# Row gather from a token table for the first experts, and the second layer's keys and values made inside its attention

### Which function is being tuned?

```python
x = x + _L0_xattn_ref(_layernorm(x, axis=-1), ctx_1024, ctx_1024, mask_BxSxS2_bf0, ...)   # 16 heads, causal
x = x + _L0_ffn_ref(_layernorm(x, axis=-1), ...)      # 16 experts 256 -> 512 -> 256, two per token
x = x + _L1_xattn_ref(_layernorm(x, axis=-1), ctx_1024, ctx_1024, ...)   # 16 heads, biases on q, k, v
x = x + _L1_ffn_ref(_layernorm(x, axis=-1), ...)      # 7 routed experts, two per token, and a shared one
```

```python
logits = jnp.einsum('sbd,de->sbe', x, Wg) + bg + bias
vals, idx = jax.lax.top_k(logits, TOP_K)
w = jax.nn.softmax(vals - jnp.max(vals, axis=-1, keepdims=True), axis=-1)
cw = jnp.einsum('sbk,sbke->sbe', w, jax.nn.one_hot(idx, NUM_EXPERTS, dtype=x.dtype))
h = jax.nn.relu(jnp.einsum('sbd,edh->esbh', x, W1) + b1[:, None, None, :])
y = jnp.einsum('esbh,ehd->esbd', h, W2) + b2[:, None, None, :]
out = jnp.einsum('esbd,sbe->sbd', y, cw)
```

### Which lines change?

The first routing no longer fills slots by scatter. It stores the normalised rows once, in token order, and loads the first experts' biases. At the start of the first experts' block VectorE splits each slot into block and lane and makes, for each of 32 groups of 128 picks, two masks (lane by 128, and block by 47 times the token's number); 32 accumulated matmuls add them up to a table that holds the token of every lane of every block. GpSimd then gathers the rows of each block by that table; lanes that no pick fills hold token 0. There are 47 blocks in place of 48, and ScalarE issues the stores that GpSimd issued. The loops of both routing blocks are unrolled and write their rows directly, without a copy on GpSimd. The block for the second layer's keys and values is gone: the second attention makes them as the first does, the first two sequences' ahead of its queries, the rest inside the batches, with the value bias added on GpSimd. The zero fill of the first experts' row table is gone.

```diff
-NB0 = 2 * T // P + E0
+NB0 = (2 * T + E0 * (P - 1)) // P
...
-def keys_block(nc, m, W, parts_dram, ctxT, vals, scatter):
-
-    ctx = ExitStack()
...
-            for c in range(2):
-                for t in range(NT):
-                    if c * NT + t >= 2:
-                        pool.wait_ge(slots_filled[t % 2], 16 * ((c * NT + t) // 2))
-                    pool.indirect_dma_start(to, bass.IndirectOffsetOnAxis(ap=m["slot"][:, c, t:t + 1], axis=0),
-                                            rows[:, t, :], None, bounds_check=to.shape[0] - 1,
-                                            oob_is_err=False).then_inc(slots_filled[t % 2], 16)
...
-    KINDS = (1, 0) if ctxT is not None else (0,)
+    KINDS = (1, 0)
...
+            if ye is not None:
+                for f in range(FEED):
+                    store_and_load(f, 0, 1)
                     load_context(f + FEED)
-                elif f == 0:
-                    load_stack(sp, ks, 1, parts_dram, 1, 1, stacks_loaded[1])
+                for f in range(FEED):
+                    store_and_load(f, 1, 0)
...
-                    last = pool.tensor_copy(v[:, n % 2, t, :, 0:DK], vals[:, n * TPB + t])
+                    to = v[:, n % 2, t, :, 0:DK]
+                    if biased:
+                        last = pool.tensor_tensor(to, vals[:, n * TPB + t], bvb[:].rearrange("p (h d) -> p h d", h=H), ALU.add)
+                    else:
+                        last = pool.tensor_copy(to, vals[:, n * TPB + t])
...
-            prepare(0, 1, 1)
-            if 1 in KINDS:
+            if ye is not None:
+                split(dve, 0, 1)
+                prepare(0, 1, 1)
+                prepare(1, 1, 2)
+                split(dve, 1, 1)
+            else:
+                prepare(0, 1, 1)
                 split(dve, 0, 1)
                 prepare(1, NORM - 1, 2)
-            else:
-                prepare(1, 1, 2)
             split(dve, 0, 0)
...
+            if ye is not None:
+                prepare(NORM - 1, 1, 3)
+            else:
                 split(dve, 1, 1)
-            else:
-                prepare(NORM - 1, 1, 3)
...
+            if ye is not None:
+                act.wait_ge(wk_loaded, 32)
+                for f in range(FEED):
+                    take_whole(f, f, 1)
+                    take_values(f)
...
+            pe.wait_ge(wk_loaded, 16 * (1 + biased))
+            if ye is not None:
+                for f in range(FEED):
                     for c in range(DC):
                         make_keys(f, f, 0, c)
+                    if f == 0:
+                        pe.wait_ge(wv_loaded, 16)
+                    for t in range(TPB):
+                        make_values(f, f, t)
+            for f in range(FEED):
+                if ye is None:
+                    for c in range(DC):
+                        make_keys(f, f, 0, c)
+                else:
+                    pe.wait_ge(v_taken, f + 1)
...
+            if biases:
+                b1, b2, b_loaded = biases
+                sp.dma_start(b1[:], a["b1"]).then_inc(b_loaded, 16)
+                sp.dma_start(b2[:].rearrange("p e d -> p (e d)"), a["b2"].rearrange("e d -> (e d)").partition_broadcast(P)).then_inc(b_loaded, 16)
+                for n in range(B):
+                    sp.wait_ge(h_ready, n + 1)
+                    sp.dma_start(rows[n * S:(n + 1) * S, :].rearrange("(t p) d -> p t d", p=P),
+                                 hall[:, n * TPB:(n + 1) * TPB]).then_inc(rows_stored, 16)
+                sp.wait_ge(rows_stored, 16 * B)
...
-                    pool.tensor_copy(hall[:, bass.ds((2 * i + j) * TPB, TPB), :], hs[:, j]).then_inc(kept_copy[j], 1)
...
+            for n in range(B):
+                for t in range(TPB):
+                    k = n * TPB + t
+                    last = dve.tensor_scalar(hn[:, n, t, :] if capped else hall[:, k], m["xres"][:, k], m["mv"][:, k:k + 1, 0], m["rstd"][:, k:k + 1],
+                                             ALU.subtract, ALU.mult)
...
-                dve.tensor_copy(m["slot"][:].rearrange("p c t -> p (c t)"), pos[:])
+                dve.tensor_copy(m["place"][:], pos[:])
...
+            def load(i, j):
+
+                n = RING * i + j
+                e = sp.value_load(m["block_expert"][0:1, bass.ds(n, 1)], min_val=0, max_val=E0 - 1)
+                sp.wait_ge(y_made, free(n))
+                sp.dma_start(w[:, j], a["W_0"][bass.ds(e, 1)].rearrange("a p f -> p (a f)")).then_inc(w_loaded[j], 16)
+
+            with sp.Fori(0, ROUNDS) as i:
                 for j in range(RING):
-                    n = RING * i + j
-                    e = sp.value_load(m["block_expert"][0:1, bass.ds(n, 1)], min_val=0, max_val=E0 - 1)
-
-                    sp.wait_ge(turned, free(n))
-                    sp.dma_start(x[:, j], xe[bass.ds(n * P, P), :]).then_inc(x_loaded[j], 16)
-
-                    sp.wait_ge(y_made, free(n))
-                    sp.dma_start(w[:, j], a["W_0"][bass.ds(e, 1)].rearrange("a p f -> p (a f)")).then_inc(w_loaded[j], 16)
+                    load(i, j)
...
-            def store(i, j):
-
-                n = RING * i + j
-                pool.wait_ge(y_ready, ready(n, 2))
-                pool.dma_start(ye[bass.ds(n * P, P), :], y[:, j]).then_inc(y_stored[j], 16)
...
+            pool.wait_ge(owners_ready, 1)
+            for n in range(NB0):
+                pool.wait_ge(turned, free(n))
+                pool.indirect_dma_start(x[:, n % RING], None, rows, bass.IndirectOffsetOnAxis(ap=owner[:, n:n + 1], axis=0)).then_inc(x_loaded[n % RING], 16)
...
+            def store(i, j):
+
+                n = RING * i + j
+                act.wait_ge(y_ready, ready(n, 2))
+                act.dma_start(ye[bass.ds(n * P, P), :], y[:, j]).then_inc(y_stored[j], 16)
+
+            hide(0, 0)
+            hide(0, 1)
+            with act.Fori(0, ROUNDS) as i:
                 for j in range(RING):
-                    n = RING * i + j
-                    e = act.value_load(m["block_expert"][0:1, bass.ds(n, 1)], min_val=0, max_val=E0 - 1)
-                    act.wait_ge(hid_made, ready(n, MADE))
-
-                    act.wait_ge(y_made, free(n) + Y_MADE - 2)
-                    for f in range(FC0):
-                        last = act.activation(hid[:, j % 2, f, :], ps[:, HB + j % 2, f * P:(f + 1) * P], ACT.Relu,
-                                              bias=b1[:, bass.ds(e, 1), f])
-                    last.then_inc(hid_ready, 1)
+                    hide(*at(i, j + 2))
+                    store(i, j)
...
+            place = m["place"]
+            dve.tensor_scalar(shifted[:], place[:], -(P - 1) / 2, 1.0 / P, ALU.add, ALU.mult)
+            dve.drain()
+            dve.tensor_scalar(blk[:], shifted[:], ROUNDER, None, ALU.add)
+            dve.drain()
+            dve.tensor_scalar(blk[:], blk[:], ROUNDER, None, ALU.subtract)
+            dve.drain()
+            dve.scalar_tensor_tensor(out=lane[:], in0=blk[:], scalar=-float(P), in1=place[:], op0=ALU.mult, op1=ALU.add)
+            dve.drain()
+            for k in range(2 * NT):
+                dve.tensor_scalar(in_lane[:, k], m["count"][:], lane[:, k:k + 1], None, ALU.is_equal)
+                last = dve.tensor_scalar(in_block[:, k], m["count"][:, 0:NB0], blk[:, k:k + 1], m["token"][:, k % NT:k % NT + 1],
+                                         ALU.is_equal, ALU.mult)
+                if k % MARKS == MARKS - 1:
+                    last.then_inc(marks_ready, 1)
+            dve.wait_ge(owners_made, 1)
+            dve.tensor_copy(owner[:], ps[:, OB, 0:NB0]).then_inc(owners_ready, 1)
...
+            for k in range(2 * NT):
+                if k % MARKS == 0:
+                    pe.wait_ge(marks_ready, k // MARKS + 1)
+                last = pe.matmul(ps[:, OB, 0:NB0], in_lane[:, k], in_block[:, k], start=k == 0, stop=k == 2 * NT - 1)
+            last.then_inc(owners_made, 1)
...
-        xe0 = nc.dram_tensor("rows0", (ROWS0, D), F32, kind="Internal").ap()
+        rows0 = nc.dram_tensor("rows0", (T, D), F32, kind="Internal").ap()
...
-            attend_block(nc, m, 0, W[0], parts[0], vals, (xe0, xe1), x=a["x"], ctxT=a["ctxT"], masks=a["masks"], constants=True)
+            attend_block(nc, m, 0, W[0], parts[0], vals, (xe1,), a["ctxT"], x=a["x"], masks=a["masks"], constants=True)
+        with nc.sbuf_tensor("b1", [P, E0, FC0], F32) as b1, nc.sbuf_tensor("b2", [P, E0, D], F32) as b2:
+            with signals(nc, m["resting"]) as signal:
+                b_loaded = signal("b_loaded")
+                with nc.sbuf_tensor("hall_0", [P, NT, D], F32) as hall:
+                    route_block(nc, m, 0, E0, a, hall, biases=(b1, b2, b_loaded), rows=rows0)
+                experts0_block(nc, m, a, rows0, ye0, b1, b2, b_loaded)
         with nc.sbuf_tensor("vals_1", [P, NT, H, DK], F32) as vals:
-            with nc.sbuf_tensor("hall_0", [P, NT, D], F32) as hall:
-                route_block(nc, m, 0, E0, a, hall)
-
```

(167 more changed lines are left out.)

257 lines of the change are left out of this document (75 added, 182 removed).

### What does the profiler show before the change?

One profiled execution on the slowest core, in us unless ns is written; L12 is line 12 of the kernel. 1 busy time (PEld: TensorE's weight loads), 2 busy tenths in 40 slices (PEclk: granted clock), 3 DMA queues, 4 the chain that ended last, 5 costly groups with the idle time before them and its releaser, 6 DMA issues. The chain is left out here.

```text
span 1389.3 us, 26425 instructions
## 1 busy us (share of the span) xinstructions
PE 1157.5 (83%) x8532; PEld 1010.5 (73%) x8532; DVE 702.9 (51%) x1546; ACT 588.9 (42%) x1194; POOL 351.9 (25%) x497
## 2 busy tenths in 40 slices
PE   5999987644599999247789856999999999999997
PEld 4787865633588888124545545999999999999997
DVE  6655554443122221255677856545555555555556
ACT  2666754111122222125577822434444444444432
POOL 5546540144011111446343012520000000000152
PEclk9999998578699999558899975999999999999999
DMA  7765760044799997363556321112322322322132
GB/s 190 151 194 146 195 215 2 0 134 154 281 330 320 331 330 277 95 136 66 80 84 86 59 99 46 68 60 78 102 77 93 105 84 80 112 79 82 49 88 88
DMA packets 88919, 182.24 MB, mean 131 GB/s; under 512 B 11747, under 2 KB 58525, under 8 KB 82448
## 3 DMA queue, kind: packets, MB, share of 16 engines
q1 hardware_dynamic: 76528, 141.40, 36.7%
q0 software_dynamic: 12320, 39.94, 8.5%
HBM read 134.29 MB, written 47.72 MB: 131 GB/s over the span
## 5 line engine op out<-in xcount | busy, mean ns | idle before, releaser
L2071 PE MATMUL e_ps<-xT_e,wp_e 128*128 128x384 f32 (+1 forms) x1344 | 245.1, 331 | 4.0 <-DVE wp_e L1945 4.0
L2071 PEld LDWEIGHTS e_ps<-xT_e,wp_e 128*128 128x128 f32 x1344 | 221.7, 188 | 5.4 <-issue 4.1
L725 DVE TENSOR_REDUCE att_ps<-att_ps 128x2 f32<-128x512 f32 (+1 forms) x224 | 154.8, 696 | 122.7 <-PE att_ps L1057 66.7
L970 ACT ACTIVATE probs<-att_ps 128x384 f32<-128x384 f32 (+1 forms) x256 | 129.9, 544 | 47.4 <-PE att_ps L1089 31.2
L1903 ACT ACTIVATE act_a_e<-e_ps 128x256 f32<-128x256 f32 (+2 forms) x176 | 77.8, 442 | 160.4 <-PE e_ps L2071 154.2
L2001 DVE TENSOR_TENSOR hid_e<-act_a_e,e_ps 128x256 f32<-128x256 f32 (+2 forms) x176 | 87.0, 494 | 115.8 <-ACT act_a_e L1903 99.1
L2088 PE MATMUL e_ps<-wp_e,hidp_e 128*128 128x256 f32 (+1 forms) x1008 | 138.3, 281 | 2.9 <-DVE xres L1961 1.2
L1907 ACT ACTIVATE hidp_e<-hid_e 128x256 fp32r<-128x256 f32 (+2 forms) x176 | 83.8, 476 | 126.9 <-DVE hid_e L2001 120.4
L2003 DVE TENSOR_TENSOR hidp_e<-hid_e,hidp_e 128x256 fp32r<-128x256 f32 (+2 forms) x176 | 87.9, 499 | 95.4 <-ACT hidp_e L1907 91.5
L2088 PEld LDWEIGHTS e_ps<-wp_e,hidp_e 128*128 128x128 f32 (+1 forms) x1008 | 130.5, 183 | 4.9 <-issue 4.1
L1055 PE MATMUL att_ps<-ks,qs 96*128 96x256 bf16 (+1 forms) x512 | 107.7, 279 | 31.3 <-DMA qs<-parts 21.3
(11 more groups left out here) (209 smaller groups left out, 1918.6 us busy)
## 6 DMA issues: line engine op xcount, KB each, us to landing
w_e<-in_W SPq DMA_DIRECT2D x48, 1024.0 KB, 7.7
w_e<-in_W SPq DMA_DIRECT2D x57, 384.0 KB, 3.0
ks<-parts SPq DMA_DIRECT2D x96, 128.0 KB, 4.3
qs<-parts SPq DMA_DIRECT2D x96, 128.0 KB, 7.4
parts<-cut SPq DMA_DIRECT2D x24, 384.0 KB, 3.0
rows<-zeros POOLq DMA_DIRECT2D x8, 768.0 KB, 7.3
x_e<-rows SPq DMA_DIRECT2D x48, 128.0 KB, 6.8
done<-y_e POOLq DMA_DIRECT2D x48, 128.0 KB, 6.5
```

Of the source, the lines that this page charges most:

```text
L725: dve.tensor_reduce(tops_at(at[3])[:, qt, x0:x0 + heads], src, AX.X, ALU.max).then_inc(reduced, 1)
L970: act.activation(probs[:, g % 2, x0, 0:WIDE], ps[:, TB + x0 % RING, 0:WIDE], ACT.Exp, scale=DK ** -0.5).then_inc(exped, 1)
L2071: last = pe.matmul(ps[:, bank + u % 2, 0:n], weights(lot, c, pw)[:, (b * DC + d) * P:(b * DC + d + 1) * P], xT[:, px, d, t0:t0 + n], start ...
```

### How long did it take before?

| what | value |
|---|---|
| time, median of 3 runs | 1388.95 us (1388.15 to 1389.63) |
| profiled execution: its time | 1391.05 us |
| its span | 1389.3 us |
| TensorE matmuls busy | 1157.5 us (83%) |
| TensorE weight loads busy | 1010.5 us (73%) |
| VectorE busy | 702.9 us (51%) |
| ScalarE busy | 588.9 us (42%) |
| GpSimd busy | 351.9 us (25%) |
| moved by DMA | 182.24 MB, 131 GB/s over the span |

### What happened to the run time?

Faster: a run takes 4.2% less time than it did.

| | median, us | lowest to highest | runs |
|---|---|---|---|
| before | 1389.29 | 1388.15 to 1390.31 | 4 |
| after | 1331.20 | 1329.94 to 1331.71 | 4 |

The ratio is 0.9581, with a 95% interval of 0.9564 to 0.9597: 58 us less.

A forecast was written before the change was run, and what follows sets the result against it. TensorE was taken not to set the pace between first routing and experts, where scatters and idle engines did. From 1389 us: 48 (barrier), 4 (blocks), 3 (routings) off, 8 (batches), 4 (start) added: 1346 us, range 1331 to 1363.

The forecast's parts named there:

- The price of the table: Between routing and first experts: masks, sums, first gather and first turn take 28 us, 16 of them for 64 masks.
- 47 blocks instead of 48: First experts: a block costs about 4 us with TensorE full, so 47 in place of 48 save 4 us.
- its case against the change: Second attention's six batches grow 8 us each, gathers delay experts 0.3 us a block; about 1400 us, slower at 0.04.
- the forecast charged 8 us: Second attention's batches: keys' and values' matmuls, 2 us a batch for six sequences, charged 8 us in all.
- the splits and the round trip: Start of the second attention: two splits on VectorE and the keys' round trip cost 4 us.
- The routings: Both routing blocks: losing a copy and loop waits saves 3 us.
- the sum of 1346: Whole kernel: the forecast time in us, 1389 - 48 - 4 - 3 + 8 + 4.
- the barrier's term: Between first routing and first experts: some 76 us taken out, the experts' matmuls 28 us after routing, 48 us earlier.

### Why was the prediction right, and which terms were off?

**The main cause of the outcome: two chains that held the first experts up are both gone.** Before the change, 82.7 us passed from the routing's last sums of slots to the first expert matmul; after it 28.0, which is 54.7 of the 59.3 us that the two profiled executions differ by. The forecast put a gain of 48 us there. Its reading was right that everything between routing and experts was a barrier to TensorE and not work of it: 32 scatters one after another (59.1 us of issuing), with the keys' matmuls and their transfers beside them. The experiments show that each chain alone is nearly enough to keep the barrier. With the token table in place of the scatters, but the keys' block left in front of it, 75.3 us passed there; with the keys moved alone, and the scatters and the zero fill left in place, 69.6. In the whole time the two kernels took 1367.1 and 1374.3 us, where the kernel before took 1387.8 beside them: gains of 20.7 and 13.5 us, together 34.2, while both at once gained 58. The other 24 us come from the barrier, where 7.4 and 13.1 us stand against 54.7. Before, the two chains ran side by side, so that the stage kept the length of whichever was left. With the table alone, though, it was made behind the keys' block and not beside it. No run tried it beside, so how short the stage gets with the keys' block in it is not shown.

**The price of the table was a little too high.** The forecast allowed 28 us from the end of routing to the first expert matmul, 16 of them for 64 masks. The masks took 13 us (280.0 to 293): 277 ns for 128 columns, as estimated, and 300 for 47, where 200 had been estimated, but one began before the other had ended, so that 64 took less than the sum of their times. TensorE's sums of masks, at half clock, were done 2 to 3 us later. With the routing's end taken as before, 6.4 us after its last sums, the whole was 21.6 us.

**47 blocks instead of 48 saved nothing; the forecast had 4 us.** It priced a block by TensorE's matmuls, at about 4 us (its two terms make 4.0 without the transposes it names), and put no cost of the gather into its sum; a cost of 0.3 us a block stood only in its case against the change. The stage went from 193.2 us for 48 blocks, 4.02 each, to 193.6 for 47. With the same 47 blocks loaded straight, in a kernel that kept the scatters, it took 185.0 us: DMA at 334 GB/s against 313 with the gather, and TensorE's wait for weights at 3.7 us against 10.2. So the step that failed is the gather at no cost: it took 0.18 us a block, some 8 us in all (6 to 10 by the other kernels with the gather, which took 191.0 to 195.4 us). The rows were early; the weights beside them came late. Of the 8.2 us by which straight loads beat the kernel before, one block is 4.0; the rest came with other edits, such as the stores from ScalarE, and no run separates it.

**The second attention's batches became shorter, where the forecast charged 8 us.** First to last score matmul went from 195.6 to 190.3 us. The forecast had the work too small: it took 8 matmuls of 0.24 us, 2 us a batch, but that is the time of one of the two records of a float32 matmul, and the keys and values take 4.1 us a batch (12.4 in three). It had the effect wrong as well. The 5.3 us have three parts. The first two batches became 4.0 us shorter (64.0 to 60.0). There the longer start had let the gathers get further: the last one was issued 21.5 us after the first score matmul, before 30.6; that this is the reason is not shown. The third to fifth became 4.0 us shorter (74.8 to 70.8). The last three became 2.7 us longer (56.8 to 59.5); the granted clock was at 1.00 there before as well, and 4.4 us of matmul time that came in cost 2.7.

In the middle part, taken over three steady batches, TensorE's busy time grew only from 61.2 to 65.3 us and the granted clock rose from 0.93 to 1.00. Before, TensorE stood still for up to 2.3 us at a time on VectorE's row maxima (18.1 us in the whole attention, 7.4 after), and between its two levels of 1.2 and 2.4 GHz the clock went to the lower one for 3.4 us in each of these batches, behind such a halt. This is what the Trainium skill, in TensorE: Matmul & The Clock Gate, section "What's actually happening", puts as "the default state is throttled, and activity releases the throttle"; the trace agrees. Filler matmuls in the same places, with no work on other engines, raised the clock to 1.00 without the keys too: 24.3 us a batch became 23.75 in the two best batches, about half of the 1.2 us a batch that the change gained there. Other batches became longer with them, and the way from first to last score matmul went from 195.4 to 198.9 us. So a clock that pays for added work is shown for the steady batches alone, and the runs don't separate what gave the rest.

**Its start became longer, by 13.9 us instead of 4.** From the first gather of expert results to the first score matmul 51.3 us pass, 37.4 before. The timeline of the queue on SyncE after the change (start, length, what):

```profile
528.66 0.38 SPq L139 DMA_DIRECT2D parts<-cut  x1
531.44 2.65 SPq L146 DMA_DIRECT2D ks<-parts  x6
534.14 0.42 SPq L395 DMA_DIRECT2D cst<-in_ctxT  x1
534.61 0.47 SPq L139 DMA_DIRECT2D parts<-cut  x1
541.89 2.65 SPq L146 DMA_DIRECT2D qs<-parts  x6
```

The same of the kernel before:

```profile
591.61 0.39 SPq L265 DMA_DIRECT2D parts<-cut  x1
594.37 2.67 SPq L272 DMA_DIRECT2D qs<-parts  x6
```

Keys and queries of two sequences are four round trips through memory (store, wait, load) in one queue that works in order. The first queries' store follows at 534.6 us on the second keys' loads, 35.6 us after the first gather (before: 591.6, 25.3 us after it), and takes 7.3 us to land instead of 2.8, while the DMA engines are 0.93 busy and TensorE does nothing:

```profile
530.00:550.00 20.00, 0.00 (x0) 0.00 (x0) 8.23 (x22) 2.38 (x5) 7.16 (x8) 0.50 0.93 181
```

The traces split the 13.9 us. VectorE had the first queries' parts ready 32.5 us after the first gather instead of 25.3: 7.2 us later, 5.3 of them its split of the second keys, which came first. The store then stood 3.1 us behind the keys' loads in the queue, where before it left at once. Its landing took 4.5 us more, and the loads that followed were 1.0 us quicker. With the attention of before put back the start took 37.7 us, so the new order as a whole is the cause; that the busy DMA engines slowed the landing is not shown by a run. The forecast had seen the splits and the round trip, at 4 us, but not that both would stand ahead of the queries.

**Left out of the sum: 12.5 us.** The first attention ended 8.0 us earlier. The forecast counted nothing for the dropped zero fill and gave no reason. With a 6.3 MB fill put back and nothing else changed, the routing began 6.4 us later and GpSimd stood still for 36.1 us inside its splits of the keys and queries (8.2 without); in the whole time 2.7 us of it were left. And the first gather of expert results followed 4.7 us after the last expert matmul instead of 9.2. Before, GpSimd issued the experts' stores and waited 7.4 us for them to land ahead of its first gather; the kernel after the change, the one with the keys in a block of their own and the one that kept the scatters, which all store from ScalarE, show 4.4 to 4.7 us. No run changes this alone.

**The routings: 3 us were forecast, none came.** From first transpose to last sums the first went from 37.1 to 36.6 us, and from last score to first scatter the second went from 61.1 to 61.7. So the loops' waits and the copy were not what held them up.

So the sum of 1346 was 15 us too high: the barrier's term by 6.7, the batches by 13.3 and the two forgotten terms by 12.5 on one side; the start by 9.9, the blocks by 4.4 and the routings by about 3 on the other. The mechanism of the main term was right. That the total came within 15 us, with 32.5 us of errors on one side and 17.3 on the other, is in part luck.

### What carries over to other kernels?

When two chains run side by side in a stage that nothing else can pass, price the stage by what stays when one of them goes: here either alone took 7 or 13 us off the stage and both 55. A stretch in which every engine is idle or only issues transfers is worth a table built by compute engines that stand idle anyway, even at half clock; some 15 us of masks and sums replaced 59 us of scatters. Work moved into a stage whose TensorE often waits may cost nothing where halts had lowered the clock, part of its time where the clock was full, and most at the start, so look at the start's queue of round trips by itself.

### What was not expected of the hardware?

- More matmuls can make a batch shorter: with 16 more in two batches (7.8 us of work at full clock) these took 47.5 us instead of 48.6, with the granted clock at 1.00 instead of 0.93. It did not last: over all eight batches the same filler cost 3.5 us (198.9 against 195.4).
- A store issued by GpSimd can delay GpSimd's own arithmetic: with two zero stores issued per batch, the second instruction of its splits began some 7 to 8 us late (36.1 us in five waits, against 8.2 us in six with one store). Whether the wait is for the store's landing or for its descriptors, the runs don't tell.
- Gathering rows of 1 KB by a table beside 1 MB weight loads lowers what the DMA engines move: 313 GB/s at 0.93 busy, against 334 at 0.96 with straight loads of as many rows (323 at 0.94 in the kernel before, whose stores came from GpSimd). What slows the weights, no run shows. The Trainium skill, in DMA: Bandwidth & Descriptors, section "SWDGE vs HWDGE vs iDMA", says that descriptors of transfers issued from GpSimd are computed in software and those from SyncE made by hardware. The issue times fit that, 949 ns for a gather and 338 ns for a straight load of the same 128 KB.
- 32 indirect scatters are issued within 49.9 us when nothing else runs and within 59.1 us beside the transfers of the keys' block: 1.6 and 1.9 us from one to the next, while GpSimd takes 0.98 us to issue one.
